# Scan layers: segment sums over rows of direction and step, step sizes spread by GpSimd, skip factors on the kernel's diagonal

## The diff under test

The decays of the two directions lay side by side in the same rows. Now TensorE turns them, so that for each column the 128 partitions hold direction and step, and a single product with a 128x64 matrix gives its segment sum; VectorE spreads the decays of the first column of each group, GpSimd those of the second. GpSimd also spreads the step sizes over reach and adds the two directions; VectorE adds the two directions of the products of B and C and multiplies. The skip factors are added to the diagonal of that, before the exponential is multiplied in, and the diagonal matrices with their products are gone. The softplus is rewritten in 7 steps without a reciprocal. VectorE makes one of the turned copies, ScalarE the other.

```diff
-SP_STEPS = 8
+SP_STEPS, SP_ACTS = 7, 2
...
 WAYS = 2
-CONST = {"ident": P, "segf": P, "segb": P, "reach": WAYS * L, "own": L, "tri": NE * NE}
...
-        def decays_and_reach(g):
-            return AD[:, g, :, :].unsqueeze(3).broadcast_to([P, WAYS, NH, L]), REACH.unsqueeze(2).broadcast_to([P, WAYS, NH, L])
-        def sizes_and_products(g):
-            return DT[:, g, :, :].unsqueeze(3).broadcast_to([P, WAYS, NH, L]), GM[:, g, :, :].unsqueeze(2).broadcast_to([P, WAYS, NH, L])
+        def decays_and_reach(decays):
+            shape = [P, GROUPS, NH, L]
+            return decays.unsqueeze(3).broadcast_to(shape), FAR.unsqueeze(1).unsqueeze(1).broadcast_to(shape)
+        GF_STEPS, GH_STEPS = 2, 2
+        def sizes_and_reach(g):
+            return DT[:, g, :, :].unsqueeze(3).broadcast_to([P, WAYS, NH, L]), REACH.unsqueeze(2).broadcast_to([P, WAYS, NH, L])
+        def reaching(g):
+            both = GM_PS[g][:, 0:L + 2]
+            return bass.AP(both.tensor, both.offset, [both.ap[0], [2, WAYS], [1, L]])
...
                 n //= 2
+            def decays(y):
+                pool.wait_ge(ad_placed, y + 1)
+                wait(pool, seg_filled[1], y)
+                pool.tensor_tensor(DEC[:, 1, :, :, :], *decays_and_reach(ADT[:, :, :]), ALU.mult).then_inc(dec_made[1], 1)
+            def sizes_by_step(y, g):
+                pool.wait_ge(sp_step, SP_STEPS * (y + 1))
+                wait(pool, w_made[g], y)
+                pool.tensor_tensor(GH[:, g, :, :, :], *sizes_and_reach(g), ALU.mult).then_inc(gf_step[g], 1)
+                pool.wait_ge(gf_step[g], GF_STEPS * y + 1)
+                pool.tensor_tensor(GH[:, g, 0, :, :], GH[:, g, 0, :, :], GH[:, g, 1, :, :], ALU.add).then_inc(gf_step[g], 1)
+            for y in range(LAYERS):
+                sizes_by_step(y, 0)
+                decays(y)
+                sizes_by_step(y, 1)
             for t in range(TILES):
...
-                v, m, na, diff, den, r, kept, ln, e, f = (SP[:, n, :] for n in range(10))
+                v, na, e, ln, diff, lost, kept = (SP[:, n, :] for n in range(7))
                 if step == 1:
                     dve.wait_ge(dt_filled, y + 1)
                     done = V.tensor_tensor(v.rearrange("p (b h) -> p b h", h=NH), DT_PS[:, 0:GROUPS * WAYS * NH].rearrange("p (b h) -> p b h", h=NH),
                                            small("dtb").unsqueeze(1).broadcast_to([P, GROUPS * WAYS, NH]), ALU.add)
                 elif step == 3:
-                    dve.wait_ge(sp_exp, y + 1)
+                    dve.wait_ge(sp_act, SP_ACTS * y + 1)
                     done = V.tensor_scalar(diff, e, 1.0, 1.0, ALU.add, ALU.subtract)
                 else:
                     dve.wait_ge(sp_step, SP_STEPS * y + step - 1)
                     if step == 2:
-                        V.tensor_scalar(m, v, 0.0, None, ALU.max)
                         done = V.scalar_tensor_tensor(na, v, -1.0, v, ALU.mult, ALU.min)
                     elif step == 4:
-                        V.scalar_tensor_tensor(kept, diff, 0.0, e, ALU.is_equal, ALU.mult)
-                        done = V.scalar_tensor_tensor(den, diff, 0.0, diff, ALU.is_equal, ALU.add)
+                        done = V.tensor_tensor(lost, e, diff, ALU.subtract)
                     elif step == 5:
-                        done = V.reciprocal(r, den)
+                        done = V.scalar_tensor_tensor(kept, v, 0.0, lost, ALU.max, ALU.add)
                     elif step == 6:
-                        V.tensor_tensor(kept, kept, m, ALU.add)
-                        done = V.tensor_tensor(r, r, e, ALU.mult)
-                    elif step == 7:
-                        dve.wait_ge(sp_ln, y + 1)
-                        done = V.tensor_tensor(f, ln, r, ALU.mult)
+                        dve.wait_ge(sp_act, SP_ACTS * (y + 1))
+                        done = V.tensor_tensor(DT[:, :, :, :].rearrange("p g w h -> p (g w h)"), ln, kept, ALU.add)
                     else:
-                        done = V.tensor_tensor(DT[:, :, :, :].rearrange("p g w h -> p (g w h)"), f, kept, ALU.add)
+                        done = V.tensor_tensor(AD[:, :, :, :].rearrange("p g w h -> p (g w) h"), DT[:, :, :, :].rearrange("p g w h -> p (g w) h"),
+                                               ANEG[:, :].unsqueeze(1).broadcast_to([P, GROUPS * WAYS, NH]), ALU.mult)
                 done.then_inc(sp_step, 1)
-            def log_decays(y):
-                dve.wait_ge(sp_step, SP_STEPS * (y + 1))
-                V.tensor_tensor(AD[:, :, :, :].rearrange("p g w h -> p (g w) h"), DT[:, :, :, :].rearrange("p g w h -> p (g w) h"),
-                                ANEG[:, :].unsqueeze(1).broadcast_to([P, GROUPS * WAYS, NH]), ALU.mult).then_inc(ad_made, 1)
-            def decays(y, g):
-                dve.wait_ge(ad_made, y + 1)
-                V.tensor_tensor(DEC[:, g, :, :, :], *decays_and_reach(g), ALU.mult).then_inc(dec_made[g], 1)
+            def decays(y):
+                dve.wait_ge(ad_turned, y + 1)
+                V.tensor_tensor(DEC[:, 0, :, :, :], *decays_and_reach(ADT_PS[0]), ALU.mult).then_inc(dec_made[0], 1)
+            def turned_copy(y):
+                V.tensor_copy(XT[:, 0, :].rearrange("p (k f) -> p k f", f=P), turned(0)).then_inc(xt_made[0], 1)
             def tap(y, k):
...
                 dve.wait_ge(gm_filled, y + 1)
-                V.tensor_tensor(GM[:, g, :, :], GM_PS[g][:, 0:WAYS * L].rearrange("p (w l) -> p w l", l=L), REACH, ALU.mult).then_inc(gm_made, 1)
+                V.tensor_tensor(GM[:, g, :, :], reaching(g), REACH, ALU.mult).then_inc(gm_made, 1)
             def skip_factors(y, g):
                 dve.wait_ge(xt_filled[g], y + 1)
                 V.tensor_tensor(GD[:, g, :], XT_PS[g][:, P:P + NH], small("drow"), ALU.add).then_inc(gd_made[g], 1)
-            def skip_diagonals(y, g):
+            def skips_added(y, g):
                 dve.wait_ge(gd_made[g], y + 1)
-                V.tensor_tensor(DG[:, g, :, :], GD[:, g, :].unsqueeze(2).broadcast_to([P, NH, L]),
-                                OWN.unsqueeze(1).broadcast_to([P, NH, L]), ALU.mult).then_inc(dg_made[g], 1)
+                dve.wait_ge(gh_step[g], GH_STEPS * y + 1)
+                for h in range(NH):
+                    last = V.scalar_tensor_tensor(GH[:, g, 0, h, :], OWN, GD[:, g, h:h + 1], GH[:, g, 0, h, :], ALU.mult, ALU.add)
+                last.then_inc(gh_step[g], 1)
+            def products_summed(y):
+                dve.wait_ge(gm_made, GROUPS * (y + 1))
+                V.tensor_tensor(GM[:, :, 0, :], GM[:, :, 0, :], GM[:, :, 1, :], ALU.add).then_inc(gm_summed, 1)
             def scaled_products(y, g):
-                dve.wait_ge(gm_made, GROUPS * y + g + 1)
-                V.tensor_tensor(GH[:, g, :, :, :], *sizes_and_products(g), ALU.mult).then_inc(gh_made[g], 1)
-            def both_ways(y, g):
-                dve.wait_ge(gh_made[g], y + 1)
-                V.tensor_tensor(GH[:, g, 0, :, :], GH[:, g, 0, :, :], GH[:, g, 1, :, :], ALU.add).then_inc(gs_step[g], 1)
+                dve.wait_ge(gm_summed, y + 1)
+                dve.wait_ge(gf_step[g], GF_STEPS * (y + 1))
+                V.tensor_tensor(GH[:, g, 0, :, :], GH[:, g, 0, :, :], GM[:, g, 0, :].unsqueeze(1).broadcast_to([P, NH, L]), ALU.mult).then_inc(gh_step[g], 1)
             def kernel_of_steps(y, g):
-                dve.wait_ge(gs_step[g], y + 1)
+                dve.wait_ge(gh_step[g], GH_STEPS * (y + 1))
                 dve.wait_ge(seg_exp[g], y + 1)
...
                 for step in range(1, SP_STEPS + 1):
                     softplus(y, step)
-                    if 1 < step < SP_STEPS:
-                        tap(y, step - 2)
-                log_decays(y)
-                tap(y, TAPS - 1)
-                for g in range(GROUPS):
-                    decays(y, g)
+                    if step in (2, 4, 5, 6):
+                        tap(y, (2, 4, 5, 6).index(step))
+                for k in range(4, TAPS):
+                    tap(y, k)
+                decays(y)
                 for g in range(GROUPS):
                     reaching_products(y, g)
-                scaled_products(y, 0)
-                both_ways(y, 0)
+                products_summed(y)
+                for g in range(GROUPS):
+                    scaled_products(y, g)
                 skip_factors(y, 0)
-                skip_diagonals(y, 0)
-                scaled_products(y, 1)
-                both_ways(y, 1)
+                turned_copy(y)
+                skips_added(y, 0)
                 skip_factors(y, 1)
                 kernel_of_steps(y, 0)
-                skip_diagonals(y, 1)
+                skips_added(y, 1)
                 kernel_of_steps(y, 1)
                 for g in range(GROUPS):
...
             for y in range(LAYERS):
                 act.wait_ge(sp_step, SP_STEPS * y + 2)
-                A.activation(SP[:, 8, :], SP[:, 2, :], ACT.Exp).then_inc(sp_exp, 1)
-                act.wait_ge(sp_exp, y + 1)
```

(89 more changed lines are left out.)

## The program it belongs to

```python
def _hydra(u, in_w, conv_w, conv_b, dt_bias, A_log, D, fcD_w, norm_w, out_w):
    z, xBC, dt2 = split(u @ in_w.T)
    dt_fw = softplus(dt2[..., :NH] + dt_bias)
    dt_bw = softplus(flip(dt2[..., NH:], 1) + dt_bias)
    xs, Bm, Cm = split(silu(causal_conv(xBC, conv_w, conv_b)))
    A = -exp(A_log)
    # scan: h = exp(dt * A) * h + dt * x * B;  y = h . C
    # y_fw: scan(xs, dt_fw, A, Bm, Cm); y_bw: the same from the other end
    y = (y_fw, one step later) + (y_bw, one step earlier)
    y = y + xs * repeat(xs @ fcD_w.T + D, HD)         # the skip
    yz = y * silu(z)
    return (yz * rsqrt(mean(yz * yz) + 1e-05) * norm_w) @ out_w.T
```

## Where the time went without the edit

| | before |
|---|---|
| time, median of 3 runs | 280.56 us |
| the profiled execution's own time | 277.36 us |
| its span (slowest core) | 275.6 us |
| TensorE busy | 240.0 us (87%) |
| VectorE busy | 105.2 us (38%) |
| ScalarE busy | 80.7 us (29%) |
| GpSimd busy | 30.6 us (11%) |
| chain that ended last: DMA | 60% |
| chain that ended last: TensorE | 36% |

### Profiler output for the unedited kernel

The page is one execution under the profiler, slowest core; times in us unless marked ns, Lnnn a source line. Parts: engine busy times, 40 slices in busy tenths (PEclk is TensorE's granted clock), DMA queues, the critical chain, the costliest instruction groups (busy, mean ns, idle before and its releaser), DMA issues.

```text
span 275.6 us, 5572 instructions; the slowest of 8 cores (274.0 to 275.6 us)
## 1 busy us (share of the span) xinstructions
PE 240.0 (87%) x2256; PEld 160.1 (58%) x2256; DVE 105.2 (38%) x324; ACT 80.7 (29%) x221; POOL 30.6 (11%) x101
## 2 busy tenths in 40 slices
PE   0189998888699978888989998899979999999994
PEld 0278555555455645555556665565645679888842
DVE  0623111142125324211413343341304346989863
ACT  1014121111112213221112222221311254885753
POOL 7200000000000000000000001220000059000000
PEclk9999999999889999999999999999979999999999
DMA  7999999999999999999999999999999983000004
GB/s 177 296 314 328 328 314 347 319 347 326 329 336 328 341 330 328 335 345 333 340 328 352 321 354 321 339 322 346 327 342 298 338 227 142 2 2 4 2 0 153
DMA packets 8937, 75.54 MB, mean 274 GB/s; under 512 B 1104, under 2 KB 1616, under 8 KB 3920
## 3 DMA queue, kind: packets, MB, share of 16 engines
q1 hardware_dynamic: 8912, 75.19, 82.6%
HBM read 74.14 MB, written 1.05 MB: 273 GB/s over the span
## 4 chain that ended last, share of the span: by engine, by line
DMA 60%; PE 36%; SPq 2%; DVE 1%; issue 1%; ACT 0%
DMA K<-ctx 60%; PE CT_PS L1084 13%; PE S_PS L1322 3%; PE S_PS L1111 2%; PE CTX_PS L1150 2%; PE GEN_PS L1183 1%; SPq L331 1%; PE CT_PS L1183 1%; PE C_PS L1116 1%; PE CTX_PS L1158 1%; PE CTX_PS L1375 1%; PE CT_PS L1386 1%; PE GEN_PS L1330 1%; PE GEN_PS L1395 1%; PE PT_PS L1395 1%
## 5 line engine op out<-in xcount | busy, mean ns | idle before, releaser
L1084 PE MATMUL CT_PS<-K,KEYW 128*64 128x256 f32 x1024 | 125.8, 388 | 17.5 <-DMA K<-ctx 17.0
L1084 PEld LDWEIGHTS CT_PS<-K,KEYW 128*64 128x64 f32 x1024 | 73.2, 138 | 51.3 <-issue 14.1
L501 DVE TENSOR_REDUCE NEGMAX<-S_PS 128x1 f32<-128x257 f32 x32 | 13.5, 421 | 96.0 <-PE S_PS L1111 95.8
L895 ACT ACTIVATE PR<-S_PS,NEGMAX 128x257 f32<-128x257 f32 x32 | 15.3, 477 | 103.9 <-DVE NEGMAX L501 103.9
L422 POOL COPY PL<-PR 128x1 f32<-128x1 f32 x32 | 5.9, 184 | 185.2 <-DVE PR L511 185.2
L888 ACT COPY CT<-CT_PS 128x256 f32<-128x256 f32 x32 | 11.9, 373 | 48.8 <-PE CT_PS L1084 48.8
L1111 PE MATMUL S_PS<-CT,QB 128*128 128x257 f32 x64 | 22.4, 433 | 0.1
L1111 PEld LDWEIGHTS S_PS<-CT,QB 128*128 128x128 f32 x64 | 10.0, 198 | 10.0 <-issue 9.6
L517 DVE TENSOR_TENSOR PD<-PT_PS,CONSTS 32x512 f32<-32x512 f32 x7 | 4.8, 679 | 26.6 <-PE PT_PS L1131 26.6
L1150 PE MATMUL CTX_PS<-PT,C 128*64 128x64 f32 x256 | 14.5, 234 | 0.0
L1124 PE MATMUL PT_PS<-CONSTS,PR 128*128 128x128 f32 x64 | 14.0, 300 | 0.1
(11 more groups left out here) (282 smaller groups left out, 275.6 us busy)
## 6 DMA issues: line engine op xcount, KB each, us to landing
K<-ctx SPq DMA_DIRECT2D x25, 2048.0 KB, 26.0
K<-ctx SPq DMA_DIRECT2D x12, 1024.0 KB, 25.0
X<-x SPq DMA_DIRECT2D x1, 1024.0 KB, 8.1
QUERYW<-queryw SPq DMA_DIRECT2D x1, 1024.0 KB, 10.7
K<-ctx SPq DMA_DIRECT2D x2, 512.0 KB, 24.3
K<-ctx SPq DMA_DIRECT2D x4, 256.0 KB, 24.9
out<-XN SPq DMA_DIRECT2D x4, 256.0 KB, 2.3
WA<-wa SPq DMA_DIRECT2D x1, 784.0 KB, 23.9
```

Source lines behind the costliest of these rows:

```text
L501: V.reduce_max(NEGMAX[:, i % 2:i % 2 + 1], S_PS[i % 2][:, 0:NKV], AX.X, negate=True).then_inc(max_made, 1)
L895: A.activation(PR[:, i % 2, :], S_PS[i % 2][:, 0:NKV], ACT.Exp, bias=NEGMAX[:, one], scale=1.0, accum_out=SUMS[:, one]).then_inc(exp_made, 1)
L1084: last = mm(CT_PS[i % 2][c * LKV:(c + 1) * LKV, 0:KMAIN], WKV[:, e, :], K[:, i % SLOTS, e, c, :], start=e == 0, stop=e == EC - 1)
```

## On the chip

The edit cost 1.7% of the run time.

The changed kernel took 283.35 us (median of 5 runs, 282.39 to 284.58 us) against 280.56 us. The ratio is 1.0167, 95% interval 1.0132 to 1.0201: the change makes the kernel slower by 1.3 to 2.0%. Two of the five executions of the kernel before took 292.55 and 298.33 us, over 5% more than its fastest (277.95 us); they count in its median, but in no ratio, which is one reason why the ratio is larger than the two medians tell. The profiled execution took 284.58 us, with a span of 282.8 us on core 6.

The account below looks back on a forecast made before the run. In the scan layers TensorE and VectorE run neck and neck; waiting for GpSimd ends the last kernel product 0.6 us later, skip products give back 0.15 us, two layers about 0.9 us more: 281.4 us, range 279.4 to 283.0 us.

Parts of the forecast that it names:

- TensorE and VectorE end side by side: Scan layers, kernel before: last step-kernel product leaves VectorE at 258.61 us; TensorE's second group's results follow it.
- a group's segment sum: TensorE, scan layers: 1.03 us a group put into two array halves side by side, at half the time.
- GpSimd's queue: Step sizes spread over reach: three products (1.05 us each), two sums (0.75 us), some 5 us, ending near 256.6 us.
- its start 2.9 us into the layer: GpSimd's queue can start once the step sizes stand, about 251.6 us after the change, 252.48 us before.
- VectorE did wait for it in order: VectorE's second scaled product waits for GpSimd's step sizes, where the old one began at 256.17 us.
- A set of four skip additions: VectorE, behind the second scaled product: 0.55 us each of two sets, from 0.17 us for 16 elements.
- What stands behind GpSimd's queue: VectorE, behind the second scaled product: copy 0.35 us, two addition sets 0.55 us each, two kernel products 0.4 us each.
- The last kernel product: VectorE, scan layer: ends near 259.2 us, 0.6 us later than before.
- The sum: Last kernel product 0.6 us later, 0.15 us given back by the skip products; two layers: about 0.9 us more.
- the skip products that no longer stand ahead of the results: TensorE, after the last kernel product: their removal gives back 0.15 us.
- when GpSimd's queue is done: Rival: done by 255.5 us, shorter VectorE queue decides, 0.4 us earlier a layer, 279.8 us; no separate chance given.
- a gain forecast at 0.5 us a layer: Follow-up's forecast, both edits: last kernel product at 9.5 us, not 10.05, if GpSimd's queue still delays VectorE; layers 26.0 us.

## Review

### Why the prediction was wrong

The prediction was 281.4 us with a range of 279.4 to 283.0 us. It said slower, by 0.9 us; the kernel became slower by 1.67% (1.32 to 2.01%), some 4.7 us, and the measured 283.35 us lies above the range.

**The main cause.** The slowdown comes from the skip part of the change: VectorE adds the skip factors by four additions a group, 0.86 us together, where it made one diagonal of 0.42 us, and TensorE's skip products are gone. (A layer's last work on VectorE is the kernel products, which make W; TensorE's results, W times the turned x, wait for them.) With the diagonals and the skip products put back into the changed kernel, and everything else left as changed, the two layers took 27.07 us on every core, as against 29.9 to 32.1 us in the changed kernel and 27.0 to 27.1 us in the kernel before (the whole kernel took 274.41 and 274.69 us, against 273.83 and 274.04 us of the kernel before on the same chip); with VectorE's second scaled product (the one that waits for GpSimd) moved back behind the first diagonal as well, the whole kernel was level with before (ratio 0.9991, 0.9964 to 1.0019). The loss has two halves. One is the chain: the last kernel product ends 1.0 us later in the first layer and 1.2 us in the second. The other is TensorE's clock: TensorE idles 1.0 us (first layer) or 1.15 us (second layer) ahead of the first group's results and 0.8 us ahead of the second's, and in 10 or 11 of the 16 layers of the eight cores the granted clock then fell to 0.50, and the rest of the layer, 3.1 us elsewhere, took up to 4.7 us. With products of constants in the first of the two idle stretches, and nothing else changed, the clock held in all 16 layers and the kernel took 281.10 us (ratio 1.0080) where the changed kernel on the same chip took 283.31 us (ratio 1.0167): by the ratios 0.87%, or 2.4 us, is the clock's share, and 0.8%, 2.2 us, the chain's. Their intervals, 1.0118 to 1.0215 and 1.0043 to 1.0116, leave the split rough.

**What was right.** The prediction had TensorE and VectorE end side by side in the kernel before, and they did. It put a group's segment sum at half of 1.03 us; it took 0.65 us, and TensorE now idles 1.8 to 1.9 us a layer where it had no gap. GpSimd's queue was forecast at some 5 us and took 4.77 us, its start 2.9 us into the layer was met (2.94 us), and VectorE did wait for it in order, 0.69 us. The scaled product that began at 259.12 us under GpSimd's of 258.89 to 259.98 us took 1.15 us, its twin with GpSimd done 0.43 us, and on every core in both layers the two took 1.15 us and 0.42 or 0.43 us. In the changed kernel this cost nothing, as VectorE had to wait for GpSimd anyway.

**The term that was mis-sized.** A set of four skip additions was put at 0.55 us, from the 0.17 us of an operation on 16 elements; it took 0.86 us, or 0.6 us a layer more for the two sets. What stands behind GpSimd's queue took 3.4 us, from 260.85 to 264.26 us, where 2.6 us were forecast, and the additions are 0.6 us of that difference of 0.8 us. The last kernel product was forecast 0.6 us later than before and came 1.0 to 1.2 us later. Four operations on 64 elements (0.86 us) cost twice one on 256 (0.42 us): the time did not shrink in step with the elements, and one of 16 still took 0.17 us.

**The step that failed.** The sum ended with the last kernel product and took what follows for granted, less 0.15 us for the skip products that no longer stand ahead of the results. What follows took 3.08 us at best instead of 2.99 us, and up to 4.7 us where the clock had fallen. The prediction had seen that TensorE would lose work while VectorE's end came later, but put the price of that idle time, the clock, at nothing. This term alone takes the time out of the range: with the clock held the kernel was slower by 0.8%, which on 280.56 us would be 282.8 us (an estimate). Even so the loss is 2.2 us and not 0.9 us, for the additions and because what follows got 0.09 us longer a layer and not 0.15 us shorter. Core 3 shows the clock's price in the first layer: a granted clock of 1.00 up to the end of the second idle stretch, 0.50 behind it, from 245.5 to 248 us, and 1.00 again from 249 us; four 128x128 products took 1.06 us in between, and four of the same shape 0.61 us after.

**GpSimd's queue was not the main cause.** The prediction let the time be decided by when GpSimd's queue is done. With the second scaled product moved so that VectorE no longer waited for it, the last kernel product came 0.51 us (first layer) and 0.65 us (second layer) earlier, the clock held, and both layers took 28.2 us; so the wait is part of the loss as long as the skip additions stand behind it. But with the skip products restored the same 0.69 us wait was there and the layers took 27.07 us. With both edits the chain gained only 0.15 us in one layer, because VectorE then waited 0.31 us for ScalarE's exponential, which stands behind a table load of 1.28 us. The skip part alone on the kernel before cost 1.6 us over both layers, without a fall of the clock; in the changed kernel, with the clock held, it cost more, 2.3 us (29.4 us against 27.07 us with the products restored).

What stays open: why the clock falls in one layer and not in the next on the same core. The idle stretches are alike on all cores, to 0.02 us in a layer. The kernel with the moved product (0.50 and 0.78 us) and the one with the skip part alone (0.54 to 0.64 and 0.78 us) showed no fall in any of 16 layers, the changed kernel (1.00 to 1.16 and 0.78 us) in 10 or 11 of 16. But the first two have one trace each, from a chip on which the changed kernel was not run, so it is not shown that the shorter stretch is what held their clock; that is shown for the filled stretch alone, on the changed kernel's own chip.

### What to carry to other kernels

Work taken off TensorE was no gain here, where VectorE ended beside it, but a loss: with the skip products back the layers took no longer than before (27.07 us), and without them TensorE idled 1.8 to 1.9 us a layer. Before moving work from one engine to another, list what each chain would wait for next; here VectorE, TensorE and ScalarE's exponential came due within about half a microsecond, and with the products back a gain forecast at 0.5 us a layer ran into the exponential and came to 0.15 us in one layer. On VectorE one operation on 256 elements (0.42 us) beat four on 64 (0.86 us).

### What the runs showed of the hardware

The granted clock fell to 0.50 in 10 or 11 of 16 layers with idle stretches of 1.0 to 1.16 us and 0.78 us and under 0.5 us of products between them, on two cores within 0.1 us of the start of the second group's results (which took 0.35 and 0.37 us instead of 0.27 us), and the rest of a layer with a fall took 0.5 to 1.6 us more. With two 128x128x256 products of constants in the first idle stretch it stayed at 1.00 in 16 of 16 layers on the same chip. VectorE's scaled product of 256 elements took 1.15 us while GpSimd's product of 512 ran, and 0.42 or 0.43 us with GpSimd done, in 16 of 16 layers of the changed kernel; that the one slows the other was not tested by a run of its own. Two 128x64 matmuls of 256 columns into the two halves of the array took 0.65 us where two 128x128 ones took 1.03 us, more than half. Four additions on 64 elements took 0.86 us on VectorE, one product of 256 elements 0.42 us.
